# A gate's work per group in six parts in place of five

**Profile.** The page is one execution under the profiler, slowest core; times in us unless marked ns, Lnnn a source line. Parts: engine busy times, 40 slices in busy tenths (PEclk is TensorE's granted clock), DMA queues, the critical chain, the costliest instruction groups (busy, mean ns, idle before and its releaser), DMA issues. The chain is left out here.

```text
span 1594.4 us, 27588 instructions
## 1 busy us (share of the span) xinstructions
PE 1134.7 (71%) x7812; PEld 926.7 (58%) x7812; DVE 1138.5 (71%) x2559; ACT 795.1 (50%) x2218; POOL 639.6 (40%) x677
## 2 busy tenths in 40 slices
PE   0303234254779999999999998599999999998300
PEld 0203123042458777878778776488888888887300
DVE  5685988989657878788787886377665655655276
ACT  1423323233136666666666665366666666665200
POOL 6000000000013257777777777265676544443100
PEclk9999999999999999999999999799999999999755
DMA  9999999998000111111111111466777665666398
GB/s 378 426 425 375 406 398 424 368 421 302 4 1 2 53 59 39 42 39 39 41 37 42 39 39 49 119 194 194 235 224 218 190 191 180 189 176 191 109 352 328
DMA packets 145346, 300.50 MB, mean 188 GB/s; under 512 B 53377, under 2 KB 112723, under 8 KB 134515
## 3 DMA queue, kind: packets, MB, share of 16 engines
q1 hardware_dynamic: 101404, 243.82, 42.8%
q0 software_dynamic: 22608, 41.29, 7.8%
q10 hardware_dynamic: 21255, 14.48, 2.9%
HBM read 241.65 MB, written 57.50 MB: 188 GB/s over the span
## 5 line engine op out<-in xcount | busy, mean ns | idle before, releaser
L1083 DVE TENSOR_REDUCE h<-h 128x14 f32<-128x3584 f32 x63 | 244.5, 3881 | 74.6 <-DMA h<-in_x_dram 74.6
L1929 POOL DMA_INDIRECT y_d<-work x210 | 205.0, 976 | 224.5 <-ACT work L1758 175.9
L477 POOL DMA_INDIRECT slots_d<-h,work x256 | 251.8, 984 | 68.2 <-issue 63.1
L887 ACT ACTIVATE h<-h 128x256 f32<-128x256 f32 x294 | 117.5, 400 | 230.0 <-DMA h<-in_x_dram 132.4
L1723 PE MATMUL p_qt<-us,work 128*128 128x192 f32 x1260 | 218.3, 329 | 15.9 <-issue 15.8
L1723 PEld LDWEIGHTS p_qt<-us,work 128*128 128x128 f32 x1260 | 203.2, 190 | 29.4 <-issue 29.4
L819 POOL TENSOR_TENSOR work<-work 98x528 f32<-98x528 f32 x128 | 136.3, 1065 | 144.9 <-ACT work L989 87.4
L1839 DVE TENSOR_TENSOR xtr<-p_kd,xtr 128x512 fp32r<-128x512 f32 (+1 forms) x114 | 68.2, 640 | 116.3 <-ACT xtr L1777 116.0
L1535 PE MATMUL p_qt<-kuw,work 128*98 128x104 f32 x1536 | 149.6, 255 | 1.2 <-ACT work L999 1.2
L1535 PEld LDWEIGHTS p_qt<-kuw,work 128*98 128x98 f32 x1536 | 147.5, 167 | 2.8 <-ACT kuw L972 1.3
L1766 ACT ACTIVATE work<-p_qk,work 128x512 f32<-128x512 f32 (+1 forms) x57 | 37.5, 657 | 156.0 <-PE p_qk L1714 153.6
(11 more groups left out here) (287 smaller groups left out, 2843.4 us busy)
## 6 DMA issues: line engine op xcount, KB each, us to landing
h<-in_x_dram SPq DMA_DIRECT2D x84, 1792.0 KB, 13.1
work<-slots_d SPq DMA_DIRECT2D x48, 400.0 KB, 3.7
work<-y_d SPq DMA_DIRECT2D x64, 294.0 KB
us<-in_L_ffn_W_dram SPq DMA_DIRECT2D x57, 288.0 KB
us<-in_L_ffn_W_dram SPq DMA_DIRECT2D x57, 192.0 KB
us<-in_L_ffn_W_dram SPq DMA_DIRECT2D x114, 96.0 KB
out_dram<-work ACTq DMA_DIRECT2D x32, 294.0 KB
work<-in_L_ffn_b_dram SPq DMA_DIRECT2D x57, 96.0 KB
```

Of the source, the lines that this page charges most:

```text
L477: pool.indirect_dma_start(out=slots_d[:, :], out_offset=bass.IndirectOffsetOnAxis(ap=hbi[:, k, n:n + 1], axis=0), in_=h2v[:, n, :], in_off ...
L887: op = act.activation(part[:, j], part[:, j], ACT.Copy, accum_out=strips[:, r % RING, 3, j:j + 1])
L1083: dve.tensor_reduce(strips[:, r % RING, s, :], xt[:, s, :].rearrange("p (k j l) -> p j k l", k=PATCH, l=PATCH), AX.XY, ALU.add).then_inc(p ...
L1929: pool.indirect_dma_start(out=y_d[:, :], out_offset=bass.IndirectOffsetOnAxis(ap=ydst[:, s, q:q + 1], axis=0), in_=ys[:, s, q, :], in_offs ...
```

**Old kernel.**

- median of 3 runs: 1595.42 us (1593.99 to 1595.9)
- the profiled execution's own time: 1596.2 us
- its span: 1594.4 us
- 560 to 1000 us (attention): TensorE / VectorE / GpSimd busy: 419.89 / 350.06 / 316.25 of 440 us
- 1020 to 1330 us (experts): TensorE / VectorE / GpSimd busy: 300.45 / 200.13 / 180.64 of 310 us
- 1500 to 1594 us (sum): DMA busy share: 0.81

**Task.**

```
pooled = x.reshape(B, C, n, K, n, K).sum(axis=(3, 5))
h = einsum('bcij,ce->bije', pooled, channel_weights).reshape(B, n * n, EMBED)
h = h + attention(layernorm(h))            # softmax kernel features, 12 heads
u = layernorm(h)
topk_scores, topk_idx = top_k(u @ Wg, 2)
topk_probs = softmax(topk_scores)
y = einsum('bseh,eho->bseo', gelu(einsum('bsd,edh->bseh', u, W1) + b1), W2) + b2
h = h + sum(topk_probs[..., None] * take_along_axis(y, topk_idx[..., None], 2), 1)
```

**Modification.** A group's VectorE work is cut into six parts: the fourth is divided after its fourth instruction, and what was the fifth is the sixth. The rank products, the exponential of the gate, the row transfers and the first table come one image later. `SENT` and `rows_of` contain `PARTS`: the transfers begin at image 14 in place of 13, and `SENT`, the half-images sent in the attention stage, is 103 in place of 105. In the expert stage the eighth group's fourth and fifth part stand behind the same tile.

```diff
-        PARTS = 5
+        PARTS = 6
...
                 tt(score, second, rev, ALU.mult)
                 steps(28)
                 dve.tensor_reduce(s[6], score, AX.X, ALU.max).then_inc(gate_d, 1)
+
+            elif part == 4:
                 steps(29)
                 tt(second, rev, bc(s[6]), ALU.is_equal)
...
-                with act.Fori(2, (GB + PARTS - 1) // 2) as i:
+                with act.Fori(2, (GB + PARTS - 2) // 2) as i:
...
-                    b = GB * (q + 1) + PARTS - 1
-                    image(b, 0, gating=q)
-                    image(b + 1, 1)
+                    b = GB * (q + 1) + PARTS - 2
+                    image(b, 0)
+                    image(b + 1, 1, gating=q)
...
-                with pe.Fori(2, (GB + PARTS - 1) // 2) as i:
+                with pe.Fori(2, (GB + PARTS - 2) // 2) as i:
...
-                    b = GB * (q + 1) + PARTS - 1
-                    image(b, 0, gating=q)
-                    image(b + 1, 1, gated=q)
+                    b = GB * (q + 1) + PARTS - 2
+                    image(b, 0)
+                    image(b + 1, 1, gating=q)
                     if q < NG - 2:
-                        with pe.Fori(b // 2 + 1, (b + GB) // 2) as i:
+                        image(b + 2, 0, gated=q)
+                        image(b + 3, 1)
+                        with pe.Fori(b // 2 + 2, (b + GB) // 2) as i:
...
-                image(B - 2, 0)
+                image(B - 2, 0, gated=NG - 2)
...
                     if n < 6:
                         gate(dve, NG - 1, n - 2)
+                        if n == 5:
+                            gate(dve, NG - 1, n - 1)
                     elif n == 7:
                         gate(dve, NG - 1, PARTS - 1)
```

**After the run.** Run time went up by 0.65%.

The kernel with the change takes 1604.39 us (1603.98 to 1607.5) beside 1594.7 us for the kernel before, a ratio of 1.0065 with a 95% interval of 1.0047 to 1.0082: 7.5 to 13 us slower. The profiled execution after has a span of 1602.1 us. Where the first divided part begins, this trace is already 1.4 us earlier than the trace before (556.39 us beside 557.82 us, in the rows on the stage's length), though the work up to there is the same. So differences between the two traces are taken within a stage, from one like instruction to the next.

A forecast was written before the change was run, and what follows sets the result against it. TensorE was taken to set the attention stage's pace, at 8.05 us an image. 1595.4 us, less 7 us in attention, plus 16.5 us for tile 28's late load, gave 1605 us, between 1601 and 1609, with chance 0.91 for slower.

The forecast's parts named there:

- the gain: Attention stage: dividing the gate's fourth part takes 1.04 us off each of seven groups, about 7 us.
- the price: Expert stage, behind attention: the later last transfers delay tile 28's load and stop the pipeline once, 16 to 17 us.
- both halves fit beside an ordinary image's slack: Attention stage, VectorE: both halves of the divided part fit in the slack of an ordinary image, 8.05 us on TensorE.
- The last transfer moves from tile 24 to tile 26: Expert stage: last transfer begins near 1264.4 us, tile 28's row load near 1269.5 us, 17.3 us later.
- Nearly all of that stops the pipeline: Expert stage, tile 28: nearly all of the load's 17.3 us lateness stops the pipeline once, 16 to 17 us.
- The reason that it gave: Expert stage, load queue: the queue of tile 28's rows also holds that tile's weights back, so nearly all 17.3 us count.
- The way to the other side: Expert stage: tile 28's load has enough slack or transfers end earlier, 7 us kept, 1588.5 us; chance of faster 0.05.

**Why the prediction was right, and which of its terms were off.**

The kernel became slower by 9.7 us (1604.39 us, ratio 1.0065, interval 1.0047 to 1.0082) because the last row transfers leave two expert tiles later, and the load of tile 28's rows waits for all of them. That wait grew from 0.6 to 17.6 us, and TensorE stood still once for 15.09 us. The division of the gate's fourth part itself did gain, 5.95 us in the attention stage. With five parts and those transfers two tiles late, nothing else changed, the kernel took 1610.94 us, 16.5 us more than before; with six parts and the transfers on time it took 1588.24 us, 6.2 us less than before. The two add up to the change within a microsecond. That the forecast of 1605 us lies so close to 1604.39 us is in part luck: the gain was taken 1 us too large, the price came out near its 16.5 us only because a slower clock, which was not in the sum, made up for a shorter stop, and the terms read from the trace give a loss of 10.7 us, 1 us more than the two medians differ by.

1. *The fourth part makes VectorE late, TensorE's image takes 9.09 us instead of 8.05 us, and the division takes 1.04 us off each of seven groups, about 7 us.* The mechanism held, the size was too large: 5.95 us. The image of the first half did fall to 8.05 us. But the forecast had both halves fit beside an ordinary image's slack, and the second did not quite: its image takes 8.16 us, 0.11 us more than an ordinary one. And the image behind the last part, which took 7.97 us before in nearly every group, now takes 8.05 us. 1.04 - 0.11 - 0.08 is 0.85 us a group, and seven of those are 5.95 us. The prediction wrote down the whole excess of one image and left out that the neighbours change too.

2. *The last transfer moves from tile 24 to tile 26, and begins five steps of 1.27 us after tile 26's stores begin (four stores and the transfer's first half), so tile 28's load comes 17.3 us later.* This held closely. In the times of the trace before, the prediction had the last transfer at 1264.4 us and the load at 1269.5 us; after the change this stretch runs 8.05 us earlier (tile 27's rows are scaled from 1239.22 us instead of 1247.27 us, the gain of attention and the earlier start among it), and the two begin at 1256.36 and 1261.10 us. The load is 16.96 us later by that measure.

3. *Nearly all of that stops the pipeline, 16 to 17 us.* The sum held at 16.65 us, but it is made of two things, of which the prediction named one. The wait itself costs 15.28 us at tile 28, less than the load's lateness. Before, TensorE had about 0.9 us to spare there (scaled rows ready at 1257.41 us, transposes from 1258.27 us), and VectorE began to scale the rows 3.98 us after the issue of their load, though they had landed after 3.5 us; after the change it waited for them and began after 2.99 us. The other 1.37 us are the slower clock behind the stop (granted clock 0.50 from 1265.4 to 1268 us), which the prediction didn't count. The reason that it gave, that the same queue holds the weights of tile 28 back too, is true of the issue, 0.6 us behind the rows at 1261.71 us, but not what made the stop: TensorE's stop ended with the scaled rows, and nothing behind it waited for weights. The page "DMA: Bandwidth & Descriptors" of the Trainium skill, section "Anatomy of one DMA — SWDGE (gpsimd) path", states that a DMA's wait on a semaphore is made by the issuing sequencer ahead of dispatch; the trace after the change agrees, as the load queue issued nothing during those 17.6 us.

4. *The way to the other side: tile 28's load has slack, the 7 us are kept, 1588.5 us.* In the change as it was made the slack was far too small: the load was issued with a wait of 0.6 us before the change already, and of the 16.96 us that it came later all but 1.68 us reached TensorE. With two half-images sent in idle time ahead of the first expert tile, and the last transfer so back at tile 24, the gain was kept, at 1588.24 us. That this is so close to 1588.5 us (1595.4 - 7 is 1588.4) is luck in part: the gain was 6.2 us, and the kernel before took 1594.45 us beside that run.

**What to carry to other kernels.**

When a schedule is stretched by one step, look up every constant that is derived from its length: here one part more moved the start of a stream of transfers, and a wait far behind, which had held its queue for only 0.6 us, now held it for 17.6 us, two tiles' time. Work out the lateness of the last item of such a stream from the consumer's end, in the consumer's steps; here the price was about a step for each, 9.35 us for one tile and 16.5 us for two, at 8.7 us a step, however little work was moved. When a long piece on an engine with slack is divided, the gain is the change of the whole group's length, not the excess of the one image that it leaves.

**What the runs showed of the hardware.**

In these runs a stop of TensorE cost more than its length. In the windows of the run with five parts and the last transfers one tile late (stretch, its length, busy time and count of TensorE's matmuls, its weight loads, VectorE, ScalarE and GpSimd, then granted clock, DMA share, GB/s) the granted clock is 1.00 up to the stop, 0.86 in the mean of the stretch that holds it, 0.50 at the restart and 0.84 in the tile that follows:

```profile
1246.00:1256.00 10.00, 9.80 (x54) 8.32 (x52) 4.31 (x11) 7.08 (x16) 6.15 (x7) 1.00 0.37 102
1256.00:1263.00 7.00, 0.04 (x1) 0.00 (x0) 1.25 (x4) 1.01 (x2) 3.51 (x4) 0.86 0.60 176
1263.00:1265.00 2.00, 1.95 (x9) 1.81 (x10) 0.00 (x0) 0.00 (x0) 0.00 (x0) 0.50 0.64 181
1265.00:1273.60 8.60, 8.60 (x40) 7.96 (x39) 5.13 (x14) 4.58 (x10) 0.00 (x0) 0.84 0.35 97
```

0.50 is 1.2 of 2.4 GHz: behind this stop four transposes took 1.11 us instead of 0.60 us, and the 24 products behind them 5.54 us instead of 4.14 us. After a stop of 7.01 us the tile was 1.88 us longer, after stops of 15.09 and 15.11 us 1.37 and 1.27 us, so the extra cost did not grow with the stop in these three runs. The page "TensorE: Matmul & The Clock Gate" of the Trainium skill, section "Part 1: The HAM clock gate", states that the halved clock is the idle state and that activity releases it; the traces agree, with a granted clock of 0.50 at the restart in all three runs with a stop, and of 1.00 again from 1272 us in the trace after the change.
